# One-hot matrices by a comparison with one scalar per tile, in a graph network kernel

## The chip, the cores and the metric

One core of a Trainium2 chip runs the whole kernel. The metric is the device time of one execution in microseconds; of several executions the median counts. TensorE (PE) multiplies matrices, VectorE (DVE) and ScalarE (ACT) work on tiles, GpSimd (POOL) issues indirect DMAs, SyncE (SP) issues the plain ones.

## What is computed

The graph has 12,500 nodes with 128 features and 212,500 directed edges that are sorted by destination. The first layer averages over neighbours in both directions, the second is an attention layer over the edges:

```python
agg_s2d = _mean_aggregate(x[src], dst, n)
agg_d2s = _mean_aggregate(x[dst], src, n)
out = x @ W_self + b_self + (1.0 - ALPHA) * (agg_s2d @ W_s2d + b_s2d) + ALPHA * (agg_d2s @ W_d2s + b_d2s)
x = _layernorm(x + out)
...
scores = einsum('ehd,ehd->eh', q[src], k[tgt]) / sqrt(HD) + (curv @ Wc + bc)
probs = softmax of scores over the edges of one tgt
messages = (probs[:, :, None] * v[tgt]).reshape(scores.shape[0], -1)
out = jnp.zeros_like(x).at[src].add(messages)
out = out @ Wo + bo
x = x + out
x = layernorm(x + x + ffn(layernorm(x)))
```

## The kernel before

The edges are padded to 1664 tiles of 128, one edge per partition; four tiles are a quad (QUAD), four quads a turn (SLOTS = 4), so a stage over the edges has 104 turns. The nodes are 98 blocks (BLOCKS) of 128. Sums over edges are made on TensorE: a one-hot matrix (edge against node of a block) times the rows of the edges. A one-hot is a comparison of a row of numbers 0, 1, 2 ... (`iota`) with one number per edge.

Five stages follow one another, with a barrier between them. A short one makes tables. In each of the others POOL issues one indirect DMA per tile of 128 rows, in order:

- `stage_slots` (tiles p_): a counting sort of the edges by source block. `blocks_hot` (L641) makes the one-hot of the source blocks of a quad, 4 x 98 columns in bf16, from `iota_b` and `cols.block_b`, once per quad, two quads ahead. TensorE ranks the edges with it (L921 to L926), four SCALAR_TENSOR_TENSOR instructions at L979 pick each edge's rank, L988 makes the index, and POOL scatters the rows (L894, 1664 times). L962 makes another one-hot of 512 columns by a comparison of a loaded row with one scalar per partition.
- `stage_sums` (tiles a_): both sums of the first layer, and the node blocks. POOL gathers x rows (L1193) into `xs`, which has four quads of buffers. ACT makes the one-hot of the destinations. The sorted slots come back by plain DMAs of 9 tiles (L1131). For each group of three slot tiles (TRIPLE, six groups a turn) DVE makes `slot_hot` with one instruction of 3 x 128 columns (`slot_spread`, L1372), two groups ahead, TensorE multiplies (L1223), and DVE adds the three results to the block's sum (L1380, one after another, since they may be the same block). Before the adds DVE loads block numbers into registers (L524). DVE also adds the gathered sums (L1360, L1365) and does its share of one node block per turn (L191 to L205, L1384 to L1389). Slot work runs in turns 0 to 97, node blocks from turn 8 (FIRST_LAG) on.
- `stage_attention` (tiles b_): scores, softmax and messages; POOL gathers q rows (L1852).
- `stage_collect` (tiles d_): the messages are gathered in slot order (L2196, 108 turns of 16) and added up by source. `spread` (L2310) makes the one-hot of a quad, 4 x 128 columns, with one instruction (L2312), three quads ahead; TensorE multiplies (L2217), DVE adds (L2322). Node blocks of the second layer run from turn 11 on, and the output is stored.

The order on each engine is written out by hand. Every buffer has a semaphore for "filled" and one for "free"; POOL's `gather` waits for its index tile and for the sums of the quad that used the buffer before:

```python
            def gather(it, k):
                wait(pool, idx_set[k], it.after())
                wait(pool, summed[k], it.before())
```

Of the kernel before, what the change touches and what calls it, by code (L numbers as in the profile page):

```python
# [17 lines left out]
ALU = mybir.AluOpType  # L18
# [7 lines left out]
P = 128  # L26
# [3 lines left out]
D = 128  # L30
# [4 lines left out]
BLOCKS = -(-N_NODES // P)  # L35
# [5 lines left out]
QUAD = 4  # L41
QUADS = TILES // QUAD
SLOTS = 4
# [3 lines left out]
TRIPLE = 3  # L47
# [16 lines left out]
COLLECT_TURN = SLOTS * QUAD  # L64
# [69 lines left out]
def wait(eng, sem, value):  # L134

    if isinstance(value, Uses):
        value = value.value(sem)
    if isinstance(sem, Counted):
        sem = sem.sem
    if not (isinstance(value, int) and value <= 0):  # L140
        eng.wait_ge(sem, value)
# [8 lines left out]
def freed(sems, k, back, it, d=0, times=1):  # L150

    n = len(sems)
    return (sems[k - back], it.after(d, times)) if k >= back else (sems[k - back + n], it.before(d, times))
# [356 lines left out]
def quad_tiles(it, d, k, size=QUAD):  # L510

    t = it.q * (SLOTS * QUAD) + (d * SLOTS + k) * QUAD
    return slice(t, t + size) if isinstance(it.q, int) else bass.ds(t, size)


def quad_tile(it, d, k, u):

    t = it.q * (SLOTS * QUAD) + (d * SLOTS + k) * QUAD + u
    return slice(t, t + 1) if isinstance(it.q, int) else bass.ds(t, 1)
# [120 lines left out]

def blocks_hot(dve, sh, cols, to, it, d, k):  # L641

    return dve.tensor_tensor(to, sh.iota_b[:, None, 0:BLOCKS].to_broadcast([P, QUAD, BLOCKS]),
                             cols.block_b[:, quad_tiles(it, d, k), None].to_broadcast([P, QUAD, BLOCKS]),
                             ALU.is_equal)


def stage_places(nc, sh, cols, x, x_win):
# [190 lines left out]
def stage_slots(nc, sh, cols, x_win, attr_cols, w):  # L839

    with Scope(nc, "p_") as sc:
# [108 lines left out]
        def _(dve):  # L950
# [14 lines left out]
            def blocks(it, d, k):  # L965
                wait(dve, ranked[k], it.before(d))
                blocks_hot(dve, sh, cols, hot[:, k], it, d, k).then_inc(hot_set[k], 1)
# [90 lines left out]
def stage_sums(nc, sh, x, w, in_sum, out_sum):  # L1058
# [10 lines left out]
    with Scope(nc, "a_") as sc:  # L1069
        xs = sc.sb("xs", [P, SLOTS, QUAD, ROW])  # L1070
        gat_idx = sc.sb("gat_idx", [P, SLOTS, QUAD], I32)
        hot = sc.sb("hot", [P, 2, QUAD, P])
        dist = sc.sb("dist", [P, QUAD, P])
        ones = sc.sb("ones", [P, P])
        slots = sc.sb("slots", [P, 2, HALF_TURN, ROW])
        slot_hot = sc.sb("slot_hot", [P, 3, TRIPLE, P])
# [25 lines left out]
        idx_set, gathered, dist_set, hot_set, summed, low_added, sum_added = (sc.sem_each(n, SLOTS) for n in (  # L1102
            "idx_set", "gathered", "dist_set", "hot_set", "summed", "low_added", "sum_added"))
        slots_in, slots_kept = (sc.sem_each(n, 2) for n in ("slots_in", "slots_kept"))
        slot_hot_set, slot_summed = (sc.sem_each(n, GROUPS) for n in ("slot_hot_set", "slot_summed"))
# [245 lines left out]
        def _(dve):  # L1351
# [15 lines left out]
            def slot_spread(it, d, g):  # L1367
                h, u = g // per_half, g % per_half * TRIPLE
                if g % per_half == 0:
                    wait(dve, slots_in[h], it.after(d, 16))  # L1370
                wait(dve, *freed(slot_summed, g, 3, it, d))
                dve.tensor_tensor(slot_hot[:, g % 3], sh.iota[:, None, :].to_broadcast([P, TRIPLE, P]),  # L1372
                                  slots[:, h, u:u + TRIPLE, D + 1:D + 2].to_broadcast([P, TRIPLE, P]),
                                  ALU.is_equal).then_inc(slot_hot_set[g], 1)

            def slot_add(it, g, u, block):
                wait(dve, slot_summed[g], it.after())
# [18 lines left out]
            def slots_ahead(it, g, more):  # L1396
                d, gg = (g + 2) // GROUPS, (g + 2) % GROUPS
                if more or not d:
                    slot_spread(it, d, gg)
# [50 lines left out]
            for g in range(2):  # L1450
                slot_spread(Pass(dve, 0), 0, g)
# [621 lines left out]
def collect_tiles(it, d, k):  # L2073

    t = it.q * COLLECT_TURN + (d * SLOTS + k) * QUAD
    return slice(t, t + QUAD) if isinstance(it.q, int) else bass.ds(t, QUAD)


def run_collect_blocks(eng, turns, values, counts=(), dmas=(), several=()):

    def one(q, nodes, sums=True, loop=False):
        bp = BlockPass(eng, q, LAST_LAG, counts, dmas, several) if nodes else None
        turns(Pass(eng, q, **values) if loop else Pass(eng, q), bp, sums, not loop and q == COLLECT_TURNS - 1)
    one(0, False)
    with eng.Fori(1, LAST_LAG) as q:
        one(q, False, loop=True)
    for q in range(LAST_LAG, LAST_LAG + 4):
        one(q, True)  # L2090
    with eng.Fori(LAST_LAG + 4, COLLECT_TURNS - 1) as q:
        one(q, True, loop=True)
    one(COLLECT_TURNS - 1, True)
    for q in range(COLLECT_TURNS, BLOCKS + LAST_LAG + 3):
        one(q, True, sums=False)


def stage_collect(nc, sh, w, msg_sum, out):
# [10 lines left out]
    with Scope(nc, "d_") as sc:  # L2109
        rows = sc.sb("rows", [P, SLOTS, QUAD, D])  # L2110
        idx = sc.sb("idx", [P, SLOTS, QUAD], I32)
        hot = sc.sb("hot", [P, SLOTS, QUAD, P])
# [29 lines left out]
        idx_set, gathered, hot_set, summed = (sc.sem_each(n, SLOTS) for n in (  # L2142
            "idx_set", "gathered", "hot_set", "summed"))
# [160 lines left out]
        def _(dve):  # L2304
# [4 lines left out]

            def spread(it, d, k):  # L2310
                wait(dve, summed[k], it.before(d))
                dve.tensor_tensor(hot[:, k], sh.iota[:, None, :].to_broadcast([P, QUAD, P]),  # L2312
                                  sh.slot_low[:, collect_tiles(it, d, k), None].to_broadcast([P, QUAD, P]),
                                  ALU.is_equal).then_inc(hot_set[k], 1)

            def add(it, k):
                blocks = load_steps(nc, dve, sh.slot_block, collect_tiles(it, 0, k), BLOCKS - 1)
# [751 lines left out]
```

## Time and profile before

| | us |
|---|---|
| median of 3 runs | 8911.83 (8909.02 to 8912.19) |
| the profiled execution | 8895.11 |
| its span, first to last instruction | 8893.5 |
| POOL busy | 6563.7 |
| PE busy | 5630.9 |
| DVE busy | 5149.7 |
| ACT busy | 1932.5 |

The busy time of POOL is that of its indirect DMAs, some 970 ns each; between two of them lie 0.3 us of issue, which don't count as busy. The span of a DMA instruction on POOL is the time to issue it, not to move the data. "Idle before" is the idle time of the engine just before an instruction, and behind it what ended it; "issue" means that nothing in the profile ended it.

### The profile page before, as it was taken

Reading aid. Unit: us, or ns where it says so; the run is one execution under the profiler, and the core shown is the slowest. Engines: PE = TensorE matmul, PEld = TensorE weight load, DVE = VectorE, ACT = ScalarE, POOL = GpSimd, SP = SyncE. Lnnn points to the kernel's source line nnn. Section 1 sums busy time; section 2 is a strip of 40 time slices with the busy share of each in tenths; the row PEclk is TensorE's granted clock in tenths of the full one; section 3 lists DMA queues with packets and bytes.
Section 4 is the critical chain, followed back from the end, with each engine's and each line's share of the span. In section 5 each row is a group of like instructions: output and inputs, shape, how many; then the busy total and the mean of one; then the engine's idle time right before and its main releaser. Section 6 shows DMA issues by size and latency. Waiting matters only on the chain. (4 is left out here: it accounts for less than half of the span.)

```text
span 8893.5 us, 140317 instructions
## 1 busy us (share of the span) xinstructions
PE 5630.9 (63%) x27941; PEld 4749.7 (53%) x27942; DVE 5149.7 (58%) x17393; ACT 1932.5 (22%) x6326; POOL 6563.7 (74%) x6743
## 2 busy tenths in 40 slices
PE   3777777777467777777755555555554555555555
PEld 3776676767455655555534444344433455555454
DVE  5555555555555555555357767777673555555554
ACT  0111111111245555555411111111110111011111
POOL 2777777777677777777767777777767777777776
PEclk6667667666688898889677777778875555555666
DMA  7444454445344455545356666666652222222222
GB/s 190 132 132 132 132 133 132 132 132 133 100 124 134 132 135 135 134 135 134 99 128 157 155 156 158 159 157 156 158 144 53 57 58 58 57 58 58 58 58 50
DMA packets 1179160, 1052.56 MB, mean 118 GB/s; under 512 B 293988, under 2 KB 1016120, under 8 KB 1178312
## 3 DMA queue, kind: packets, MB, share of 16 engines
q1 hardware_dynamic: 963031, 601.02, 26.7%
q0 software_dynamic: 216064, 450.86, 19.3%
q8 instruction: 18, 0.29, 0.0%
q14 instruction: 47, 0.38, 0.0%
HBM read 762.42 MB, written 288.84 MB: 118 GB/s over the span
## 5 line engine op out<-in xcount | busy, mean ns | idle before, releaser
L2196 POOL DMA_INDIRECT d_rows<-messages,d_idx x1728 | 1678.8, 972 | 549.3 <-issue 478.1
L894 POOL DMA_INDIRECT slot_tab<-p_rows,p_slot_idx x1664 | 1634.9, 982 | 521.2 <-issue 435.1
L1852 POOL DMA_INDIRECT b_qs<-q_tab,b_gat_idx x1664 | 1626.3, 977 | 511.3 <-issue 451.7
L1193 POOL DMA_INDIRECT a_xs<-x,a_gat_idx x1664 | 1605.9, 965 | 534.3 <-issue 473.6
L2217 PE MATMUL d_sum_ps<-d_rows,d_hot 128*128 128x128 f32 x3456 | 813.3, 411 | 831.5 <-DMA d_rows<-messages,d_idx 730.1
L1870 PE MATMUL b_kv_ps<-b_win,b_hot_t 128*128 128x256 f32 x3328 | 1113.1, 504 | 170.8 <-DVE b_hot_t L1983 160.2
L2217 PEld LDWEIGHTS d_sum_ps<-d_rows,d_hot 128*128 128x128 f32 x3456 | 715.2, 306 | 918.6 <-DVE s_work L2322 470.8
L2322 DVE TENSOR_TENSOR s_work<-s_work,d_sum_ps 128x128 f32 x1728 | 495.5, 287 | 1001.0 <-PE d_sum_ps L2217 762.6
L1870 PEld LDWEIGHTS b_kv_ps<-b_win,b_hot_t 128*128 128x128 f32 x3328 | 849.2, 264 | 380.0 <-DVE b_hot_t L1983 181.8
L622 PE MATMUL p_curv_ps<-p_wc,p_attr_t 128*128 128x8 f32 x3328 | 605.4, 310 | 454.4 <-DVE p_curv L628 453.4
L622 PEld LDWEIGHTS p_curv_ps<-p_wc,p_attr_t 128*128 128x128 f32 x3328 | 589.1, 266 | 528.1 <-issue 525.2
L1223 PE MATMUL a_slot_ps<-a_slots,a_slot_hot 128*128 128x132 f32 x3528 | 600.0, 318 | 294.8 <-DVE a_slot_hot L1372 274.0
L1213 PE MATMUL a_sum_ps<-a_xs,a_hot 128*128 128x132 f32 x3328 | 604.9, 339 | 211.1 <-issue 186.6
L913 PE MATMUL p_xd_ps<-a_sums,p_hot_t 128*128 x3328 | 730.9, 390 | 0.0
L1223 PEld LDWEIGHTS a_slot_ps<-a_slots,a_slot_hot 128*128 128x128 f32 x3528 | 525.8, 223 | 347.0 <-DVE a_slot_hot L1372 325.5
L1213 PEld LDWEIGHTS a_sum_ps<-a_xs,a_hot 128*128 128x128 f32 x3328 | 538.7, 243 | 299.4 <-issue 255.1
L1372 DVE TENSOR_TENSOR a_slot_hot<-iota,a_slots 128x384 f32<-128x384 f32 x588 | 328.3, 558 | 633.2 <-issue 598.1
L913 PEld LDWEIGHTS p_xd_ps<-a_sums,p_hot_t 128*128 128x128 f32 x3328 | 648.9, 289 | 0.0
L1990 DVE TENSOR_TENSOR b_prod<-b_kv_ps,b_qs 128x512 f32<-128x512 f32 x416 | 287.6, 691 | 622.2 <-issue 338.0
L1912 ACT ACTIVATE b_vd<-b_kv_ps 128x512 f32<-128x512 f32 x416 | 248.4, 597 | 1703.7 <-DVE b_message L2013 1495.9
L988 DVE TENSOR_SCALAR p_slot_idx<-p_slot 128x4 int32<-128x4 f32 x416 | 77.5, 186 | 839.5 <-DMA slot_tab<-p_rows,p_slot_idx 839.3
L1380 DVE TENSOR_TENSOR a_sums<-a_sums,a_slot_ps 128x132 f32 x1764 | 509.9, 289 | 91.0 <-DVE a_sums L1380 67.3
(240 smaller groups left out, 8993.8 us busy)
## 6 DMA issues: line engine op xcount, KB each, us to landing
a_slots<-slot_tab SPq DMA_DIRECT2D x196, 594.0 KB
p_attr_t<-edge_attr SPq DMA_DIRECT2D x416, 256.0 KB, 2.9
messages<-b_message SPq DMA_DIRECT2D x416, 256.0 KB, 2.6
p_rel<-rel_rows SPq DMA_DIRECT2D x416, 128.0 KB, 3.5
b_rel<-rel_rows SPq DMA_DIRECT2D x416, 128.0 KB, 4.0
b_win<-kv_win SPq DMA_DIRECT2D x416, 128.0 KB, 3.9
d_rows<-messages,d_idx POOLq DMA_INDIRECT x1728, 2.6
slot_tab<-p_rows,p_slot_idx POOLq DMA_INDIRECT x1664
```

What stands on the lines that cost most here:

```text
L622: ins = pe.matmul(self.ps[:, u, :], self.attr_t[:, i, u, :], self.wc[:], start=True, stop=True)
L894: pool.indirect_dma_start(sh.slot_tab, bass.IndirectOffsetOnAxis(ap=slot_idx[:, k, u:u + 1], axis=0), rows[:, k, u, :], None).then_inc(sca ...
L913: ins = pe.matmul(xd_ps[k % 2][:, u, :], hot_t[:, k % 2, u * P:(u + 1) * P], x_win[:, bass.ds(half, 1), :], start=True, stop=True)
L1193: pool.indirect_dma_start(xs[:, k, u, 0:D], None, x, bass.IndirectOffsetOnAxis(ap=gat_idx[:, k, u:u + 1], axis=0)).then_inc(gathered[k], 16)
L1213: ins = pe.matmul(sum_ps[k % 2][:, 0:ROW], hot[:, k % 2, u, :], xs[:, k, u, :], start=(u == 0), stop=(u == QUAD - 1))
L1223: ins = pe.matmul(slot_ps[g % 3][:, u, :], slot_hot[:, g % 3, u, :], slots[:, g // per_half, g % per_half * TRIPLE + u, :], start=True, st ...
L1380: dve.tensor_tensor(to, to, slot_ps[g % 3][:, u, :], ALU.add).then_inc(slot_added[g * TRIPLE + u], 1)
L1852: pool.indirect_dma_start(qs[:, k % 4, u, :], None, sh.q_tab, bass.IndirectOffsetOnAxis(ap=gat_idx[:, k % 4, u:u + 1], axis=0)).then_inc(g ...
L1870: ins = pe.matmul(kv_ps[k % 2][:, u, :], hot_t[:, k % 2, u * P:(u + 1) * P], win[:, k % 4, :], start=True, stop=True)
L2196: pool.indirect_dma_start(rows[:, k, u, :], None, sh.messages, bass.IndirectOffsetOnAxis(ap=idx[:, k, u:u + 1], axis=0)).then_inc(gathered ...
L2217: ins = pe.matmul(sum_ps[k][:, u, :], hot[:, k, u, :], rows[:, k, u, :], start=True, stop=True)
L2322: dve.tensor_tensor(to, to, sum_ps[k][:, u, :], ALU.add).then_inc(added[k * QUAD + u].sem, 1)
```

## The change

Three one-hots are made by TENSOR_SCALAR instructions, one per tile, each of which compares `iota` with a scalar per partition, instead of one TENSOR_TENSOR for a whole group with both operands broadcast. In `stage_slots` four of 98 columns take the place of one of 392 (the scalars are now read from the f32 table `cols.block`), in `stage_sums` three of 128 that of one of 384, in `stage_collect` four of 128 that of one of 512. The last instruction of a group carries the semaphore increment, and all waits stay. A new helper gives the place of one tile in `stage_collect`.

```diff
 def blocks_hot(dve, sh, cols, to, it, d, k):
-    return dve.tensor_tensor(to, sh.iota_b[:, None, 0:BLOCKS].to_broadcast([P, QUAD, BLOCKS]),
-                             cols.block_b[:, quad_tiles(it, d, k), None].to_broadcast([P, QUAD, BLOCKS]),
-                             ALU.is_equal)
+    for u in range(QUAD):
+        ins = dve.tensor_scalar(to[:, u], sh.iota_b[:, 0:BLOCKS], cols.block[:, quad_tile(it, d, k, u)], None, ALU.is_equal)
+    return ins
...
                 wait(dve, *freed(slot_summed, g, 3, it, d))
-                dve.tensor_tensor(slot_hot[:, g % 3], sh.iota[:, None, :].to_broadcast([P, TRIPLE, P]),
-                                  slots[:, h, u:u + TRIPLE, D + 1:D + 2].to_broadcast([P, TRIPLE, P]),
-                                  ALU.is_equal).then_inc(slot_hot_set[g], 1)
+                for i in range(TRIPLE):
+                    ins = dve.tensor_scalar(slot_hot[:, g % 3, i], sh.iota[:], slots[:, h, u + i, D + 1:D + 2], None,
+                                            ALU.is_equal)
+                ins.then_inc(slot_hot_set[g], 1)
...
+def collect_tile(it, d, k, u):
+    t = it.q * COLLECT_TURN + (d * SLOTS + k) * QUAD + u
+    return slice(t, t + 1) if isinstance(it.q, int) else bass.ds(t, 1)
...
             def spread(it, d, k):
                 wait(dve, summed[k], it.before(d))
-                dve.tensor_tensor(hot[:, k], sh.iota[:, None, :].to_broadcast([P, QUAD, P]),
-                                  sh.slot_low[:, collect_tiles(it, d, k), None].to_broadcast([P, QUAD, P]),
-                                  ALU.is_equal).then_inc(hot_set[k], 1)
+                for u in range(QUAD):
+                    ins = dve.tensor_scalar(hot[:, k, u], sh.iota[:], sh.slot_low[:, collect_tile(it, d, k, u)], None,
+                                            ALU.is_equal)
+                ins.then_inc(hot_set[k], 1)
```

## Rows read from the trace of the kernel before

**Rows 1.** The page, busy time, share of the span and instructions of each engine

```profile
PE 5630.9 (63%) x27941; PEld 4749.7 (53%) x27942; DVE 5149.7 (58%) x17393; ACT 1932.5 (22%) x6326; POOL 6563.7 (74%) x6743
```

**Rows 2.** Groups by form, POOL: busy us, mean ns, idle before and its releasers

```profile
L2196 POOL DMA_INDIRECT d_rows<-messages,d_idx x1728 | 1678.8, 972 | 549.3 <-issue 478.1 <-DVE d_idx L2307 71.3
L894 POOL DMA_INDIRECT slot_tab<-p_rows,p_slot_idx x1664 | 1634.9, 982 | 521.2 <-issue 435.1 <-ACT p_rows L946 53.5 <-DVE p_slot_idx L988 32.3
...
L1193 POOL DMA_INDIRECT a_xs<-x,a_gat_idx x1664 | 1605.9, 965 | 534.3 <-issue 473.6 <-ACT a_gat_idx L1276 60.7
```

**Rows 3.** One line's instructions each: duration ns least/median/most, first and last start

```profile
L894 POOL DMA_INDIRECT slot_tab<-p_rows,p_slot_idx x1664: 954/958/1354, 162.0 to 2303.0; - x185
...
L1193 POOL DMA_INDIRECT a_xs<-x,a_gat_idx x1664: 940/944/1335, 2316.7 to 4443.2; - x185
...
L2196 POOL DMA_INDIRECT d_rows<-messages,d_idx x1728: 938/944/1485, 6648.0 to 8852.5; - x192
```

**Rows 4.** Groups, POOL, 4330 to 4440 us (end of stage a, no slot work)

```profile
L1193 POOL DMA_INDIRECT a_xs<-x,a_gat_idx x89 | 84.0, 944 | 27.1 <-issue 25.6 <-ACT a_gat_idx L1276 1.5
```

**Rows 5.** Timeline, stage a: start us, duration us, instruction

```profile
3522.67 0.55 DVE L1372 TENSOR_TENSOR a_slot_hot<-iota,a_slots 128x384 f32<-128x384 f32 x1
3522.82 1.22 POOL L1193 DMA_INDIRECT a_xs<-x,a_gat_idx  x1 [0.30 <-issue]
3523.14 0.28 DVE L1380 TENSOR_TENSOR a_sums<-a_sums,a_slot_ps 128x132 f32 x1
```

**Rows 6.** Groups by form, DVE: the three comparisons that the change touches

```profile
L1372 DVE TENSOR_TENSOR a_slot_hot<-iota,a_slots 128x384 f32<-128x384 f32 x588 | 328.3, 558 | 633.2 <-issue 598.1 <-DMA a_slots<-slot_tab 34.4
L2312 DVE TENSOR_TENSOR d_hot<-iota,slot_low 128x512 f32<-128x512 f32 x432 | 297.5, 689 | 0.0
...
L643 DVE TENSOR_TENSOR p_hot<-iota_b,e_block_b 128x392 bf16<-128x392 bf16 x416 | 234.4, 564 | 0.0
```

**Rows 7.** Groups by form, DVE: instructions with a scalar per partition

```profile
L979 DVE SCALAR_TENSOR_TENSOR p_junk<-iota,e_block,p_based 128x98 f32<-128x98 f32 x1664 | 437.2, 319 | 58.4 <-DVE e_base L975 0.2
...
L962 DVE TENSOR_SCALAR p_hot_t<-p_rel,lane 128x512 f32<-128x512 bf16 x416 | 216.3, 520 | 2.2
...
L205 DVE TENSOR_SCALAR d_normed<-d_x,d_norm_mean_var,d_norm_rstd 128x128 f32<-128x128 f32 x98 | 39.9, 407 | 3.6
...
L205 DVE TENSOR_SCALAR a_normed<-a_y_out,a_norm_mean_var,a_norm_rstd 128x128 f32<-128x128 f32 x98 | 34.0, 347 | 11.7
```

**Rows 8.** One line's instructions: duration ns least/median/most, first and last start

```profile
L962 DVE TENSOR_SCALAR p_hot_t<-p_rel,lane x416: 473/486/726, 157.2 to 2275.2; 128x512 f32<-128x512 bf16 x139
L205 DVE TENSOR_SCALAR a_normed<-a_y_out,a_norm_mean_var,a_norm_rstd x98: 345/346/419, 2551.5 to 4475.9; 128x128 f32<-128x128 f32 x98
```

**Rows 9.** Timeline, stage p: POOL's DMA and the DVE instructions behind its start

```profile
1000.63 0.95 POOL L894 DMA_INDIRECT slot_tab<-p_rows,p_slot_idx  x1 [0.30 <-issue]
1001.08 0.73 DVE L962 TENSOR_SCALAR p_hot_t<-p_rel,lane 128x512 f32<-128x512 bf16 x1
1001.73 0.17 DVE L628 TENSOR_TENSOR p_curv<-p_curv_ps,p_bc 128x32 f32<-128x32 f32 x1
```

**Rows 10.** Windows, stage a: start:end, length, busy of PE, PEld, DVE, ACT, POOL, clock, DMA

```profile
2560.00:4320.00 1760.00, 1266.01 (x7279) 1045.50 (x7279) 1038.69 (x3729) 900.46 (x3122) 1337.72 (x1386) 0.88 0.50 134
```

**Rows 11.** Waits of DVE, 2560 to 4320 us: us in total, times, longest

```profile
DVE a_sums L1360 <- PE a_sum_ps L1213: 21.5, 44, 1.6
DVE a_slot_hot L1372 <- DMA a_slots<-slot_tab: 10.9, 21, 1.1
```

**Rows 12.** Timeline, stage a: the first L1372 of two turns

```profile
3501.37 0.62 DVE L1372 TENSOR_TENSOR a_slot_hot<-iota,a_slots 128x384 f32<-128x384 f32 x1 [3.77 <-issue]
...
3521.99 0.56 DVE L1372 TENSOR_TENSOR a_slot_hot<-iota,a_slots 128x384 f32<-128x384 f32 x1 [3.71 <-issue]
```

**Rows 13.** Waits of DVE, 6900 to 8850 us (d) and 200 to 2250 us (p)

```profile
DVE s_work L2322 <- PE d_sum_ps L2217: 630.0, 295, 5.0
...
DVE p_slot_idx L988 <- DMA slot_tab<-p_rows,p_slot_idx: 813.8, 389, 3.9
```

## The prediction

> **What bounds the kernel now.** I read the page's busy line first, then the groups of instructions, then a short timeline in each stage, and last the waits by engine. GpSimd (POOL) is busiest, 6563.7 us of 8893.5 [rows 1]. Nearly all of that is four runs of indirect DMAs: the scatter at L894 in the slot stage (p), the gathers at L1193 (stage a, the sums), L1852 (stage b, attention) and L2196 (stage d, the collecting). Each is followed by 0.3 us of issue idle, and the waits of POOL hold little else [rows 2]. So the stages last as long as POOL needs for its list: a step is 0.944 + 27.1/89 = 1.249 us, and with 0.958 in p 1.263 [rows 3, 4].
>
> The reader should then compare mean with median: 982 against 958 ns in p, 965 against 944 in a, 972 against 944 in d [rows 2, 3]. Times the counts that is 40, 35 and 48 us. Something lengthens a few DMAs. In the last gathers of a, where no slot one-hot is made, the mean is 944, exactly the median [rows 4]. The timeline shows the cause: the L1372 comparison starts at 3522.67 and lasts 0.55 us; the DMA that starts inside it at 3522.82 takes 1.22 instead of 0.94, that is until 0.13 us before the comparison's end plus its own 0.94 [rows 5]. A DMA that starts while a VectorE (DVE) instruction with two SBUF tensor inputs runs is held until that one has read its last column.
> The Trainium skill says so too (SBUF — State Buffer, "Who interferes with whom"): an instruction with two SBUF inputs contends with a GpSimd instruction that reads SBUF. By that rule the trace agrees.
>
> **Part 1: what POOL gets back.** L1372 holds for its 384 columns, 0.40 us of its 558 ns; it is met by a DMA's start with a chance 0.40/1.25 and costs half of 0.40 then: 64 ns x 588 = 38 us, against 35 found, so all of a's excess is this line [rows 2, 3, 6]. L2312 holds 0.53 us: 114 ns x 432 = 49 us against the 48 found in d; I leave 4 of it to the three node additions with two inputs and give it 44. In p the same rule gives L643 (392 columns) 26 us, the 512-column TENSOR_SCALAR L962 11 and the short L979 some 7, 44 against the 40 found; L643 gets 24 [rows 2, 6, 7].
> What the new instructions cost POOL: each is a TENSOR_SCALAR of 128 columns (98 in p). The nearest row is L205 (128 columns, two per-partition scalars). If it reads two columns per step it holds for some 65 ns, and then costs 65 x 65 / (2 x 1249) = 2 ns per instruction: 3 us in d, 1 in p (shorter still). Bounds: nothing, and twice that. So POOL alone would gain 23 us in p, 34 in a and 42 in d.
>
> **Part 2: what DVE pays.** Price of one new instruction. Comparisons with two operands go at (689-558)/128 = 1.02 ns a column [rows 6]. L962 takes 486 ns for 512 columns with one scalar [rows 8], less than 512 x 1.02, so it goes at two columns a step: 262 + 224 fixed. For 128 columns: 65 + 214 to 224 = about 280 ns. Upper end: L205's 346 ns, or L979's 319 ns for 98 columns at one a step, which is 350 for 128 [rows 7, 8]. I take 280, since L962 is the same operation, types of output and scalar as here. An instruction's successor starts 0.08 us before its end (L1372: 0.55 long, next after 0.47; L962: 0.73 long, next after 0.65) [rows 5, 9], so three new ones occupy 3 x 0.20 = 0.60 us where L1372 occupied 0.475: +0.125 per triple. Per quad in d: 0.80 for 0.61; in p 4 x about 0.17 for 0.48.
> Beside that, this kind is itself held while POOL's DMA does a certain part: the L962 that starts 0.45 us behind a DMA's start lasts 0.73 instead of 0.486, until 0.69 us behind it [rows 8, 9]. The average is 520 against 486 for L962, 347 to 407 against 346 for L205 [rows 7, 8]: some 27 ns per instruction, 0.08 per triple, 0.11 per quad.
>
> Where it lies. In p DVE waits 813.8 us in 389 pieces for scatters to land, 2 us a quad [rows 13]; +0.3 us a quad is hidden there, and costs 0.3 x 416 = 125 us only if that cover were gone. In d DVE waits 630 us for TensorE in 1950 us, 6.6 us a turn of 16 gathers [rows 13]. The new spread also needs an address per instruction; the idle before L1372, in which 14 values are loaded, is 3.7 us [rows 12], 0.26 for one, and an address should not cost more. Three more are at most 0.8 us a quad, with 0.2 of occupancy and 0.1 of holding 4.4 us a turn: hidden, and three quads ahead; uncovered it would be 1.1 x 432 = 475 us.
> In a it is not hidden. From turn 8 to 97 (90 turns: slot work and node blocks together) 1386 DMAs take 1760 us, 20.32 us per 16 [rows 10]. In that stretch DVE's real waits are 21.5 us for TensorE and 10.9 for DMA, 0.37 us a turn [rows 11]. The large "issue" idle before L1372 is not slack: it is DVE's own sequencer loading block numbers into registers, and it is equally long in successive turns, 3.77 and 3.71 us [rows 12]. So DVE's own turn is about 20.0 us, level with POOL's 16 x 1.249 = 19.98. Six triples add 6 x 0.125 = 0.75 us and 6 x 0.08 = 0.48 (0.45, since POOL then issues less densely): 21.2 us. DVE becomes the pace of these turns: (21.2 - 20.32) x 90 = +79 us.
> Some is given back. POOL may run ahead: xs has four quads of buffers, 20 us of issue; I estimate that a quad and a half, some 8 us, is used now, since POOL never waits and DVE's adds are not far behind. So POOL gets about 12 us (bounds 0 and 16) further ahead, and in the last 6 turns, without slot work, DVE catches up and the stage ends with POOL's list. Turns 0 to 7 have DVE to spare and gain 2 us. Stage a: 79 - 12 - 2 = +65. What waits on the later DVE there: TensorE's slot sums (it waits for slot_hot_set), through them SyncE's next slots load, and POOL last, through summed.
> Every step that waits is otherwise as before: no wait, queue or DMA is added; the three increments come from the last instruction of a group.
>
> **Sum.** p -23, a +65, b 0, d -42: 0 us. Profiled execution: 8893.5 stays 8893 (8895.1 with what lies around it). The median of the runs, 8911.8, is 17 us above it, so I forecast 8912. About 0.2% (18 us) is what a measurement can tell from no change.
> Bounds of the likeliest case: an instruction every 0.19 us and half the holding make the turn 20.9 and the total -24; one every 0.21 and holding of 0.6 a turn make it 21.55, total about +35. Its own range is 8885 to 8955.
>
> **Rivals.**
> (1) DVE's turn in a has slack that the waits don't show (register loads that overlap the comparisons). Then POOL stays the bound everywhere: -23 - 34 - 42 = -99, 8813 us. Against it: each L1372's successor starts 0.47 us later, as its length demands, and not by the sequencer. Chance 0.15.
> (2) Slower: the new instruction takes one column a step, 0.27 us apart. Place: the 90 turns of a; price 6 x (0.81 - 0.475) = 2.0 us a turn, 22.0 us: +151 - 12 - 2 - 23 - 42 = +72, 8984 us. It decides from a spacing of about 0.21 us on. For it L205's and L979's lengths; against it L962's. Chance 0.12.
> (3) A DMA is held over the whole length of each new instruction, 0.28 us, not its columns alone: 0.28 x 0.28 / 2.5 = 31 ns, x 3392 in p and d = 106 us, so 65 - 68 + 106 = +103, 9015 us. L205 (346 ns) runs 98 + 98 times in a, yet L1372 alone accounts for a's excess. Chance 0.05.
> The Trainium skill's rule for this rival (SBUF — State Buffer, "SBUF: two separate sides", its warning on DVE and DMA): a VectorE instruction in a two-port mode keeps GpSimd from writing descriptors while it runs. It speaks against this change. Here L205 shows no such hold of a DMA, and L962 shows the other order, POOL first and DVE held; the sum does not need the rule.
> (4) Something unseen, either way: 0.08.
>
> **How the numbers follow.** The forecast case has 0.60; inside it the total falls below -18 us with 0.2, above +18 with 0.27, the rest between. Faster: 0.12 + 0.15 + 0.04 = 0.31. Slower: 0.16 + 0.12 + 0.05 + 0.02 = 0.35. Within 0.2%: 0.34. The range leaves out rival 1 (and 3) and takes in rival 2: 8860 to 8990.
>
> **What would show it.** Right: L894, L1193 and L2196 with means within 15 ns of their medians; L2312's and L1372's successors near 280 ns; POOL in a waiting for the index (ACT) or TensorE for over 0.3 us in the 90 turns, at some 21.2 us a turn, and DVE without waits there; stages p and d shorter by 23 and 42 us. Wrong: no longer waits of POOL in a (rival 1), instructions of 345 ns or more (rival 2), means of L894 and L2196 no lower than now (rival 3).

## The result, and the profile after

| kernel | median us | runs, us | ratio to before |
|---|---|---|---|
| before | 8912.2 | 8909.0 to 8918.4 | |
| after | 8866.9 | 8861.0 to 8883.5 | 0.9952 [0.994, 0.9964] |

The change takes 45 us off, where the forecast was none. The profiled execution of after took 8861.6 us, its span is 8859.9, against 8893.5 before.

The page of after, busy time of each engine:

```profile
PE 5652.0 (64%) x27941; PEld 4772.6 (54%) x27942; DVE 5410.0 (61%) x21113; ACT 1934.2 (22%) x6326; POOL 6492.9 (73%) x6743
```

VectorE works 260 us more than in [rows 1], GpSimd 71 us less. Groups of after by form, GpSimd: busy us, mean ns, idle before with what ended it.

```profile
L2203 POOL DMA_INDIRECT d_rows<-messages,d_idx x1728 | 1640.0, 949 | 550.1 <-issue 490.7 <-DVE d_idx L2314 59.4
L1853 POOL DMA_INDIRECT b_qs<-q_tab,b_gat_idx x1664 | 1632.1, 981 | 511.7 <-issue 444.6 <-DVE b_gat_idx L1978 67.1
L894 POOL DMA_INDIRECT slot_tab<-p_rows,p_slot_idx x1664 | 1623.5, 976 | 520.8 <-issue 434.6 <-DVE p_slot_idx L988 46.8 <-ACT p_rows L946 39.0
L1193 POOL DMA_INDIRECT a_xs<-x,a_gat_idx x1664 | 1579.5, 949 | 569.5 <-issue 498.1 <-ACT a_gat_idx L1276 71.4
```

The same four DMAs of after one by one: duration least/median/most in ns, first and last start.

```profile
L894 POOL DMA_INDIRECT slot_tab<-p_rows,p_slot_idx x1664: 955/962/1281, 163.1 to 2292.1; - x185
L1193 POOL DMA_INDIRECT a_xs<-x,a_gat_idx x1664: 942/947/1067, 2305.9 to 4441.1; - x185
L1853 POOL DMA_INDIRECT b_qs<-q_tab,b_gat_idx x1664: 943/947/1483, 4490.0 to 6628.3; - x185
L2203 POOL DMA_INDIRECT d_rows<-messages,d_idx x1728: 943/947/1127, 6651.7 to 8818.3; - x192
```

Against [rows 2, 3] the reader should see three things. In a and d the gap between mean and median, 21 and 28 ns before, is 2 ns: the held DMAs are all but gone, and the longest one has fallen from 1335 and 1485 ns to 1067 and 1127. In p the gap is 14 ns, from 24. And the idle time in front of L1193 has grown from 534.3 to 569.5 us, while that in front of the other DMAs is as it was: the gain in a has turned into waits. That the held DMAs are those that start inside a comparison can be counted in the traces. In a of before, 162 gathers are over 15 ns longer than the median; 153 of them start inside an L1372, which carry the whole of the stage's 35 us above the median, and by the mean they are held until 127 ns before the end of that comparison.

From the starts and durations: p lasts 12 us less, a 9 us more, d 38 us less (b 6 more, see the last section); together the 34 us between the spans.

Groups of after by form, VectorE: the three new comparisons, then the add that shows TensorE's lag in d.

```profile
L1373 DVE TENSOR_SCALAR a_slot_hot<-iota,a_slots 128x128 f32<-128x128 f32 x1764 | 417.8, 307 | 609.1 <-issue 589.7 <-DMA a_slots<-slot_tab 19.0
L2320 DVE TENSOR_SCALAR d_hot<-iota,slot_low 128x128 f32<-128x128 f32 x1728 | 391.3, 308 | 0.0
L644 DVE TENSOR_SCALAR p_hot<-iota_b,e_block 128x98 bf16<-128x98 bf16 x1664 | 315.2, 278 | 0.0
...
L2330 DVE TENSOR_TENSOR s_work<-s_work,d_sum_ps 128x128 f32 x1728 | 495.9, 287 | 859.0 <-PE d_sum_ps L2224 582.6
```

Together they are busy for 264 us more than the three lines of [rows 6], about all that VectorE's total has grown by. In d it still waits 583 us for TensorE, so the cover there held. The waits in a, 2560 to 4300 us, of after: us in total, times, longest.

```profile
POOL a_xs L1193 <- issue: 412.5, 1288, 2.1
POOL a_xs L1193 <- ACT a_gat_idx L1276: 35.8, 73, 2.6
...
DVE a_slot_hot L1373 <- issue: 518.3, 338, 3.9
...
DVE a_slot_hot L1373 <- DMA a_slots<-slot_tab: 3.6, 5, 1.0
...
DVE a_sums L1360 <- PE a_sum_ps L1213: 0.7, 1, 0.7
```

GpSimd now waits up to 2.6 us for an index or a buffer; in this stretch of before no wait of it was over 0.3 us. VectorE has lost its real waits (0.7 and 3.6 us, where [rows 11] had 21.5 and 10.9): it is the pace, as forecast, but a slight one.

How slight is seen in two windows of a. Columns as in [rows 10], the count of POOL being that of the gathers. Before:

```profile
2560.00:2900.00 340.00, 245.44 (x1400) 202.88 (x1400) 200.16 (x721) 173.50 (x602) 258.45 (x268) 0.88 0.50 134
3260.00:4300.00 1040.00, 745.50 (x4311) 613.79 (x4310) 614.60 (x2209) 532.70 (x1846) 790.17 (x820) 0.89 0.50 134
```

After:

```profile
2560.00:2900.00 340.00, 242.25 (x1398) 200.07 (x1398) 208.56 (x905) 172.25 (x597) 257.35 (x272) 0.87 0.50 134
3260.00:4300.00 1040.00, 740.74 (x4251) 612.73 (x4251) 641.25 (x2782) 527.15 (x1826) 769.87 (x811) 0.87 0.49 132
```

Sixteen gathers took 16 x 340/268 = 20.30 us at first and 20.29 later; after the change 20.0 at first, while GpSimd still had free buffers to run ahead into, and then 16 x 1040/811 = 20.52. The forecast had 21.2.

### The profile page after: what moved, and what is told of

Same layout as the page of the kernel before. It is cut to its first block and busy times, and to the rows that moved or that the text cites. A ratio compares the mean times of both kernels' runs of the same rounds, so it can differ in the third digit from the quotient of the medians.

```text
span 8859.9 us, 145363 instructions
## 1 busy us (share of the span) xinstructions
PE 5652.0 (64%) x27941; PEld 4772.6 (54%) x27942; DVE 5410.0 (61%) x21113; ACT 1934.2 (22%) x6326; POOL 6492.9 (73%) x6743
## 5 line engine op out<-in xcount | busy, mean ns | idle before, releaser
L2203 POOL DMA_INDIRECT d_rows<-messages,d_idx x1728 | 1640.0, 949 | 550.1 <-issue 490.7
L894 POOL DMA_INDIRECT slot_tab<-p_rows,p_slot_idx x1664 | 1623.5, 976 | 520.8 <-issue 434.6
L1193 POOL DMA_INDIRECT a_xs<-x,a_gat_idx x1664 | 1579.5, 949 | 569.5 <-issue 498.1
L2224 PE MATMUL d_sum_ps<-d_rows,d_hot 128*128 128x128 f32 x3456 | 781.8, 399 | 831.9 <-DMA d_rows<-messages,d_idx 549.0
L1871 PE MATMUL b_kv_ps<-b_win,b_hot_t 128*128 128x256 f32 x3328 | 1134.6, 512 | 148.5 <-DVE b_hot_t L1984 138.1
L2224 PEld LDWEIGHTS d_sum_ps<-d_rows,d_hot 128*128 128x128 f32 x3456 | 688.7, 296 | 915.3 <-DVE s_work L2330 529.9
L1871 PEld LDWEIGHTS b_kv_ps<-b_win,b_hot_t 128*128 128x128 f32 x3328 | 872.6, 271 | 362.8 <-DVE b_hot_t L1984 155.9
L1223 PE MATMUL a_slot_ps<-a_slots,a_slot_hot 128*128 128x132 f32 x3528 | 626.3, 323 | 493.5 <-DVE a_slot_hot L1373 471.4
L1373 DVE TENSOR_SCALAR a_slot_hot<-iota,a_slots 128x128 f32<-128x128 f32 x1764 | 417.8, 307 | 609.1 <-issue 589.7
L1213 PE MATMUL a_sum_ps<-a_xs,a_hot 128*128 128x132 f32 x3328 | 582.5, 332 | 60.7 <-issue 54.4
L1381 DVE TENSOR_TENSOR a_sums<-a_sums,a_slot_ps 128x132 f32 x1764 | 509.0, 289 | 90.9 <-DVE a_sums L1381 66.1
```

The source lines that it names most:

```text
L894: pool.indirect_dma_start(sh.slot_tab, bass.IndirectOffsetOnAxis(ap=slot_idx[:, k, u:u + 1], axis=0), rows[:, k, u, :], None).then_inc(sca ...
L1193: pool.indirect_dma_start(xs[:, k, u, 0:D], None, x, bass.IndirectOffsetOnAxis(ap=gat_idx[:, k, u:u + 1], axis=0)).then_inc(gathered[k], 16)
L1213: ins = pe.matmul(sum_ps[k % 2][:, 0:ROW], hot[:, k % 2, u, :], xs[:, k, u, :], start=(u == 0), stop=(u == QUAD - 1))
L1223: ins = pe.matmul(slot_ps[g % 3][:, u, :], slot_hot[:, g % 3, u, :], slots[:, g // per_half, g % per_half * TRIPLE + u, :], start=True, st ...
L1381: dve.tensor_tensor(to, to, slot_ps[g % 3][:, u, :], ALU.add).then_inc(slot_added[g * TRIPLE + u], 1)
L1871: ins = pe.matmul(kv_ps[k % 2][:, u, :], hot_t[:, k % 2, u * P:(u + 1) * P], win[:, k % 4, :], start=True, stop=True)
```

## The experiments

Two theories stand against each other. **Pace:** the change frees GpSimd in all four stages and VectorE takes the gain away in a, by its instructions' issue time; then p and d alone beat the whole change, and a kernel that shortens VectorE's turn in a gets a's gain too. **Hardly any pace:** the held DMAs of a weren't what set its time; then relief for VectorE brings nothing. For the hold itself, its cost by length squared stands against one by something in the comparison's kind. All ratios are to before on the same chip.

| run | median us | before | ratio [95%] | p, a, b, d: us |
|---|---|---|---|---|
| (before) | 8912.2 | | | 2142, 2127, 2133, 2206 |
| (after) | 8866.9 | 8912.2 | 0.9952 [0.994, 0.9964] | 2130, 2136, 2139, 2168 |
| e1_only_a | 8916.6 | 8911.6 | 1.0006 [0.9997, 1.0015] | 2160, 2141, 2136, 2207 |
| e2_only_d | 8872.8 | 8911.6 | 0.9953 [0.994, 0.9967] | 2161, 2132, 2136, 2172 |
| e3_only_p | 8873.9 | 8911.6 | 0.9958 [0.9944, 0.9971] | 2124, 2126, 2132, 2206 |
| e4_p_and_d | 8838.7 | 8911.6 | 0.9919 [0.9905, 0.9932] | 2123, 2126, 2129, 2169 |
| e5_whole_again | 8849.6 | 8903.8 | 0.9935 [0.9922, 0.9949] | 2124, 2131, 2140, 2163 |
| e6_split_tensor_tensor | 8877.7 | 8903.8 | 0.9972 [0.9961, 0.9984] | 2128, 2155, 2134, 2170 |
| e7_short_adds_in_a | 8839.2 | 8903.8 | 0.9931 [0.9917, 0.9944] | 2120, 2132, 2132, 2163 |
| e8_p_d_split_messages | 8815.4 | 8903.8 | 0.9901 [0.9886, 0.9917] | 2123, 2126, 2110, 2163 |
| e9_move_only | 8901.6 | 8904.3 | 0.9999 [0.999, 1.0008] | 2150, 2127, 2133, 2206 |
| e10_whole_moved | 8801.4 | 8904.3 | 0.9885 [0.987, 0.99] | 2121, 2097, 2133, 2163 |
| e11_moved_split_messages | 8785.5 | 8904.3 | 0.9867 [0.9852, 0.9882] | 2124, 2097, 2109, 2169 |
| e12_and_halved_expansions | 8759.1 | 8904.3 | 0.9837 [0.9823, 0.985] | 2115, 2097, 2096, 2164 |

The last column is the time from the start of the first of a stage's indirect DMAs to the end of its last, in the profiled execution.

**One part at a time.** Each run has only that part of the diff shown ahead of the prediction: a the L1372 group, d the L2312 group, p `blocks_hot`, and p with d.

> Only the slot one-hots of stage a are made by scalar comparisons. Theory (VectorE becomes the pace of the 90 full turns of stage a): turns of about 20.56 us there, GpSimd waiting for some 35 us beyond its wait at the start, DMAs of stage a at their median, stage a from 2127 to about 2136 us; whole kernel +5 to +12 us against before. Rival (GpSimd stays the pace, and the held DMAs are what the change removes): stage a 34 us shorter, whole kernel -34 us. Rival (the profiled difference of stage a is chance): no change in either.

> Only the one-hots of the collecting stage are changed. Theory (a DMA that starts within a comparison with two SBUF inputs is held to its end): excess of the DMAs of L2196's gather over their median from 48 to under 6 us, stage d 40 to 44 us shorter, kernel -40 us. Rival (the gain of the whole change has another source, or comes from the shorter sum chain): excess stays above 30 us while the stage gets shorter, or no gain.

> Only the block one-hots of the slot stage are changed. Theory: excess of the scatters from 41 to about 20 us (what is left belongs to L962 and L979), stage p 18 to 22 us shorter if the median scatter stays 958 ns, 12 us if it is 962 ns again as in the changed kernel. Rival (the longer median belongs to this part): median 962 here and 958 in the runs that leave p alone.

> The change without its part in stage a. Theory: p and d gain some 60 us together and stage a keeps its 2127 us, so 8850 to 8860 us, 8 to 10 us under the whole change. If GpSimd's base step is 3 ns longer for any changed kernel: 8865. Rival (GpSimd is the pace in a): 25 to 35 us slower than the whole change.

Part d alone gives 39 us and part p 38; both together 73, about their sum (some 60 had been expected of the pair). Part a alone costs 5 us, which its interval does not tell from none. Without a, p and d together (0.9919) clearly beat the first measurement of the whole change (0.9952). Against the second one (0.9935, below) the intervals overlap. Part a brings no gain, then, while the forecast loss of 65 us is not there either. Two expectations missed: stage d of e2_only_d is 34 us shorter in the trace, not 40 to 44, with 8 us left above the median; and the longer medians have nothing to do with part p, since e3_only_p has 958 ns and the two runs that leave p alone have 962. The window of e1_only_a:

```profile
3260.00:4300.00 1040.00, 757.95 (x4229) 627.25 (x4229) 639.88 (x2779) 523.71 (x1816) 765.95 (x807) 0.84 0.48 132
```

807 gathers are 20.62 us a turn, the same slight pace as in after.

**The whole change once more, and the hold's law.** e5_whole_again is the changed kernel. e6_split_tensor_tensor splits as finely but keeps the old kind of instruction, with two SBUF operands:

```diff
-    for u in range(QUAD):
-        ins = dve.tensor_scalar(to[:, u], sh.iota_b[:, 0:BLOCKS], cols.block[:, quad_tile(it, d, k, u)], None, ALU.is_equal)
+    for u in range(QUAD):
+        ins = dve.tensor_tensor(to[:, u], sh.iota_b[:, 0:BLOCKS],
+                                cols.block_b[:, quad_tile(it, d, k, u)].to_broadcast([P, BLOCKS]), ALU.is_equal)
```

and so in a and d.

> The whole change again, on the same chip as the next ones. If the parts add up as measured so far (slot stage -38, collecting stage -39, stage a +5): some 8845 us. If the first measurement holds: 8867 us, and the part in stage a costs 28 us beside the others instead of 5.

> The same groups are split into one instruction per tile, but each stays a comparison of two SBUF operands. Theory (a DMA that starts inside such an instruction is held to its end, so the cost goes with the square of the length): excess of the gathers in d from 48 to 12 to 16 us, in p from 41 to 53 down to some 25 to 30, and stage a again paced by VectorE (three of 0.206 us spacing for 0.475: turn about 20.65 us): kernel -30 to -50 us. Rival (the gain comes from the kind of instruction, which leaves the second input free): excess in d and p as before, kernel +10 us or more.

Groups of e6_split_tensor_tensor by form, GpSimd and then VectorE, and its window in a:

```profile
L2204 POOL DMA_INDIRECT d_rows<-messages,d_idx x1728 | 1643.4, 951 | 549.5 <-issue 487.9 <-DVE d_idx L2315 61.6
...
L1194 POOL DMA_INDIRECT a_xs<-x,a_gat_idx x1664 | 1577.8, 948 | 590.4 <-issue 491.2 <-ACT a_gat_idx L1277 99.3
...
L1374 DVE TENSOR_TENSOR a_slot_hot<-iota,a_slots 128x128 f32<-128x128 f32 x1764 | 411.0, 287 | 619.2 <-issue 591.5 <-DMA a_slots<-slot_tab 27.3
```

```profile
3260.00:4300.00 1040.00, 770.17 (x4197) 633.37 (x4196) 639.02 (x2749) 519.48 (x1800) 759.18 (x801) 0.83 0.48 131
```

The mean of d's gathers falls from 972 to 951 ns with the kind of instruction unchanged, and the sum of what lies above the median from 48 to 12 us. Of that the gathers that start inside the comparison had 44 us and now have 9; the rest belongs to additions of nodes that nobody changed. Four instructions of a quarter of the columns hold four times 1/16 as much, so a square law asks for 11. The split does most of the work, then, and the scalar operand the rest (3 us of the comparison left in after). For VectorE the scalar form isn't dearer: 287 ns here and 281 unheld there, and the turn of e6_split_tensor_tensor, 16 x 1040/801 = 20.77 us, is longer than that of after. Stage a pays for it with 2155 us, and so the kernel gains 26 us, where 30 to 50 had been expected.

**Is it the busy time of VectorE?** e7_short_adds_in_a is the whole change, with the adds of TensorE's sums at L1360 and L1365 cut to 4 of their 132 columns; it leaves the sums of incoming edges of stage a incomplete.

```diff
-                to = in_sum[0:HALF, bass.ds(low, 1), :].rearrange("p o c -> p (o c)")
-                dve.tensor_tensor(to, to, sum_ps[k % 2][0:HALF, 0:ROW], ALU.add)
+                to = in_sum[0:HALF, bass.ds(low, 1), 0:4].rearrange("p o c -> p (o c)")
+                dve.tensor_tensor(to, to, sum_ps[k % 2][0:HALF, 0:4], ALU.add)
```

> The whole change, but the two additions of the gathered sums in stage a (L1360, L1365) take 4 of their 132 columns, so the sums of the incoming edges are left incomplete. It takes 8 x 0.13 = 1.06 us a turn from VectorE and nothing from GpSimd. Theory (VectorE is the pace of the full turns of stage a under the change): turns of 20.0 to 20.1 us, no waits of GpSimd after the first turns, stage a some 35 us shorter than in the whole change (2100 us). Rival (TensorE or ScalarE, or the DMAs of the slots, set that pace): stage a stays at about 2136 us with the waits of GpSimd in place.

This missed. A window, and a stretch of VectorE's timeline of e7_short_adds_in_a (start us, us):

```profile
3260.00:4300.00 1040.00, 729.52 (x4275) 606.60 (x4275) 592.23 (x2800) 527.28 (x1828) 770.20 (x814) 0.89 0.49 133
```

```profile
3712.41 0.29 DVE L1381 TENSOR_TENSOR a_sums<-a_sums,a_slot_ps 128x132 f32 x1 [0.22 <-DVE a_sums L1381]
3712.63 0.15 DVE L1360 TENSOR_TENSOR a_sums<-a_sums,a_sum_ps 64x4 f32 x1
3712.93 0.29 DVE L1381 TENSOR_TENSOR a_sums<-a_sums,a_slot_ps 128x132 f32 x1
3713.25 0.16 DVE L1365 TENSOR_TENSOR a_sums<-a_sums,a_sum_ps 64x4 f32 x1
3713.45 0.29 DVE L1381 TENSOR_TENSOR a_sums<-a_sums,a_slot_ps 128x132 f32 x1
3714.34 0.73 DVE L1373 TENSOR_SCALAR a_slot_hot<-iota,a_slots 128x128 f32<-128x128 f32 x3 [0.61 <-issue]
```

VectorE is some 50 us less busy in that window than after (592 against 641), yet makes the same turn, 814 gathers or 20.44 us, as e5_whole_again:

```profile
3260.00:4300.00 1040.00, 731.64 (x4263) 605.09 (x4264) 643.87 (x2799) 529.72 (x1836) 770.73 (x814) 0.88 0.49 133
```

The same place of after, and the waits in a of e7_short_adds_in_a, 2560 to 4300 us:

```profile
3705.03 0.28 DVE L1360 TENSOR_TENSOR a_sums<-a_sums,a_sum_ps 64x132 f32 x1
3705.33 0.29 DVE L1381 TENSOR_TENSOR a_sums<-a_sums,a_slot_ps 128x132 f32 x1
3705.65 0.30 DVE L1365 TENSOR_TENSOR a_sums<-a_sums,a_sum_ps 64x132 f32 x1
3705.98 0.29 DVE L1381 TENSOR_TENSOR a_sums<-a_sums,a_slot_ps 128x132 f32 x1
3706.75 0.68 DVE L1373 TENSOR_SCALAR a_slot_hot<-iota,a_slots 128x128 f32<-128x128 f32 x3 [0.48 <-issue]
```

```profile
DVE a_slot_hot L1373 <- issue: 545.7, 341, 3.9
DVE a_sums L1381 <- DVE a_sums L1381: 80.6, 409, 0.2
```

Around L1360 nothing is won: the two L1381 are 0.52 us apart with the short add between them and 0.22 + 0.30 us with the full one, each waiting for the one before. Around L1365 the next L1381 does come sooner, after 0.52 us (3712.93 to 3713.45) instead of 0.65. But the comparison behind it does not: it starts 1.41 us after the L1381 at 3712.93, and 1.42 us after the one at 3705.33. The load of the next block numbers (L524) begins in both kernels 0.64 us after that L1381, in the mean of all 170 such places, however soon the last add has started. What the adds give back returns as idle time, 545.7 us of issue where after had 518.3, and 80.6 where it had 54.3. What has to be shortened is the thread of issue, that is what VectorE's sequencer does one thing after another (waits, issues, register loads), and not the sum of the busy times.

**Shortening that thread.** In the code `slot_blocks` loads block numbers into VectorE's registers, four times a turn, and only then does `slots_ahead` issue the comparisons. In the trace of after such a load takes 0.73 us for three numbers and about 1.5 for six. The move puts the comparisons first, so that the datapath works while the registers are loaded:

```diff
                     if slot_work:
-                        blocks = slot_blocks(it, k)
                         slots_ahead(it, g, more)
+                        blocks = slot_blocks(it, k)
```

> The kernel before, but in stage a the group comparison stands ahead of the register loads of block numbers instead of behind them, so VectorE's datapath compares while its sequencer loads (0.73 to 1.4 us each). Theory (VectorE's turn before is 19.8 us of its own, GpSimd's is the bound): VectorE's waits grow by about 1.5 us a turn, the held DMAs stay (excess 30 to 38 us), stage a 2120 to 2130 us, kernel within 10 us of before. Rival (VectorE set the pace of stage a already before the change): stage a 20 us or more shorter.

> The whole change with the same move: the three scalar comparisons of the first group of each step stand ahead of the register loads. It takes up to 4 x 0.59 = 2.4 us a turn from VectorE's thread. Theory (the change made VectorE the pace of stage a by its thread of issue, register loads and comparisons): GpSimd's waits fall from 49 to about 15 us, turns of 20.0 to 20.1 us, stage a 2131 down to 2097 to 2103 us, kernel some 30 us under the whole change (8817 to 8825). Rival (another engine or the slot DMAs set that pace): waits stay above 40 us and stage a at 2130.

Waits of e9_move_only in a, 2560 to 4300 us:

```profile
DVE a_sums L1360 <- PE a_sum_ps L1213: 101.9, 147, 1.8
...
DVE a_slot_hot L1372 <- DMA a_slots<-slot_tab: 13.1, 19, 1.9
```

Waits and a window of e10_whole_moved:

```profile
POOL a_xs L1193 <- issue: 399.5, 1311, 0.3
POOL a_xs L1193 <- ACT a_gat_idx L1276: 24.4, 80, 0.3
...
DVE a_sums L1360 <- PE a_sum_ps L1213: 57.3, 86, 4.2
```

```profile
3260.00:4300.00 1040.00, 772.18 (x4317) 644.35 (x4316) 659.74 (x2818) 539.83 (x1868) 786.69 (x831) 0.85 0.49 134
```

Alone the move does nothing for the time (0.9999): VectorE waits 80 us longer for TensorE than in [rows 11] (some 0.9 us a turn, where 1.5 had been expected) and nobody needs the time, because held DMAs set the pace. With the change it is worth some 45 us of the median (ratio 0.9885 against 0.9935), where 30 had been expected. 34 of them are stage a's in the traces (2131 to 2097 us), and 7 are b's, which the move does not touch. GpSimd's waits in a are at 0.3 us again, 16 gathers take 16 x 1040/831 = 20.02 us, and a takes 2097 us, 30 less than before. That is the pair that settles the first question. The change frees GpSimd in a as well, and VectorE's thread of issue kept the gain from showing: the same move brings nothing without the change, and nothing else differs between e5_whole_again and e10_whole_moved.

**The same hold elsewhere.** Stage b, which the change does not touch, has the largest gap of all in after, 981 against 947 ns. e8_p_d_split_messages and e11_moved_split_messages split the message product there, on top of e4_p_and_d and e10_whole_moved:

```diff
-                dve.tensor_tensor(message[:, k % 4].rearrange("p u (h c) -> p u h c", c=HEAD_D),
+                for i in range(QUAD):
+                    ins = dve.tensor_tensor(message[:, k % 4, i].rearrange("p (h c) -> p h c", c=HEAD_D),
```

and e12_and_halved_expansions makes, in p and b, the 512-column TENSOR_SCALAR of L962 and its like in b in two halves:

```diff
-                dve.tensor_scalar(hot_t[:, k % 2, :], rel[:, k, :], sh.lane[:], None, ALU.is_equal)\
+                for i in range(2):
+                    part = slice(i * 2 * P, (i + 1) * 2 * P)
+                    ins = dve.tensor_scalar(hot_t[:, k % 2, part], rel[:, k, part], sh.lane[:], None, ALU.is_equal)
```

> The change without its part in stage a, and the product that makes the messages in stage b (L2013, 512 columns with two SBUF inputs, 0.53 us) as four products of 128 columns. Theory of the square: the excess of the gathers in b from 52 to 55 us down to 20 to 25, b 30 us shorter, kernel 8805 to 8812 us. Rival (VectorE or TensorE become the pace in b, since 4 x 0.21 takes the place of 0.60 us per quad): excess falls but GpSimd waits, and the kernel stays at 8838 us or above.

> As the one before, and the message product of stage b as four products of 128 columns. Expected from the parts: stage b 2110 instead of 2132 to 2140 us, kernel 8790 to 8802 us, 110 us under before. Rival (the parts do not add up, GpSimd finds other holds): 8815 or more.

> As the one before, and the 512-column comparisons L962 and L1983 in two halves each. The square of the length halves their part of the excess (13 us in p, 7 in b): excess in p from 21 to about 15, in b down by 3 to 4, kernel 8 to 10 us less, unless the one more instruction per quad makes VectorE the pace in b (waits of GpSimd there).

Groups by form of e8_p_d_split_messages:

```profile
L1852 POOL DMA_INDIRECT b_qs<-q_tab,b_gat_idx x1664 | 1603.6, 964 | 511.2 <-issue 456.1 <-DVE b_gat_idx L1977 55.1
...
L2014 DVE TENSOR_TENSOR b_message<-b_vd,b_probs 128x128 f32<-128x128 f32 x1664 | 370.4, 283 | 6.2 <-issue 6.1
```

Groups by form of e12_and_halved_expansions:

```profile
L894 POOL DMA_INDIRECT slot_tab<-p_rows,p_slot_idx x1664 | 1608.2, 966 | 521.4 <-issue 440.9 <-DVE p_slot_idx L990 47.6 <-ACT p_rows L946 32.6
L1855 POOL DMA_INDIRECT b_qs<-q_tab,b_gat_idx x1664 | 1588.4, 955 | 511.7 <-issue 462.5 <-DVE b_gat_idx L1980 49.2
```

The mean of b's gathers falls to 964 and then 955 ns. Splitting the product costs VectorE 86 us more of busy time (370.4 against 284.5) and takes 23 us off b in the trace (2133 to 2110), where 30 had been expected. The count of gathers by the instruction that they start in shows why. The product had 43.4 us of b's excess in before and has 20.7 in e8_p_d_split_messages, where a quarter would be 11. Of its 151 held gathers 119 are held to 0.13 us before the end of their own piece, 11.4 us in all, just that quarter; the other 32 wait for the next piece of 128 columns as well, up to 357 ns, and make 9.3 us. Pieces with two SBUF operands that follow each other closely can so hold a DMA one after another. In d of e6_split_tensor_tensor only one gather of 121 was held beyond its own piece.

Halving the expansions brought 26 us by the medians, where 8 to 10 had been expected: from e11 to e12 b lost 13 us, p 9 and d 5. Only p's is what the halving was meant for. There the share of L962 falls from 13.9 to 4.6 us, while L979's grows from 6.5 to 9.1. In b the halved comparison itself has 9.5 us, not less than the 8.7 before, and the share of the unchanged product falls from 19.6 to 8.4; d is unchanged code. Those two moved because fewer DMAs happened to start inside an instruction that holds them, which no run was made to control. At 8759.1 us, 0.9837 [0.9823, 0.985], e12_and_halved_expansions beats both kernels.

## Why the prediction was wrong where it was

**What bounds the kernel, and the hold: right.** GpSimd's lists set all the stages but a, and the DMAs above their median were held ones: in the trace of before those that start inside L1372, L2312 and L643 have 35.5, 44.3 and 24.2 us of excess, where the prediction charged 35, 44 and 24. In d the forecast was 42 us; the traces show 38 and the median of e2_only_d 39. In a the means fell to 949, 947 and 946 ns, within 3 of the medians, so GpSimd did get its 34 back, if not in time. The Trainium skill says that an instruction with two SBUF inputs contends with GpSimd's reads (SBUF — State Buffer, "Who interferes with whom"). By that rule the trace agrees, and the runs add the size: in d 512 columns cost 44 us for 432 instructions, 103 ns each; 128 columns in e6_split_tensor_tensor 9 us for 1728, 5 ns each.

**Part p, a term that was too small: its size was taken from one execution.** Forecast -23. The medians give -38 [-50, -26] for e3_only_p. The 982 ns of [rows 2] is the lowest mean that p has without its change: it is 987 in e9_move_only and 994 in e1_only_a and e2_only_d, while with the change, and L962 whole, it is 970 to 976 in every run. Between executions with a median of 958, p shortened by 18 to 26 us (2142 and 2150 to 2124), between those with 962 by 31 (2161 to 2130). So 23 is inside what the traces show, and under the median's answer. What differs is how many scatters start inside the one comparison of 392 columns that the change replaces: 83 were held there in before, 104 in e9_move_only, 124 in e2_only_d and 143 in e1_only_a, for 24, 31, 35 and 40 us, while L962 and L979 together had 13 to 19 in all four. The excess that [rows 2] gave was the least of the four. Why the starts fall so differently from one execution to the next is open.

**Part a, the term that failed.** The direction held: VectorE became the pace of the turns, its waits went away, GpSimd ran ahead on its buffers and then waited up to 2.6 us. The price was wrong. Two terms of "20.0 + 0.75 + 0.45 = 21.2 us":

- *0.45 us for being held.* The row it was built on is right: a TENSOR_SCALAR that meets a certain part of a DMA is longer (307 ns in the mean against a median of 281, 26 ns where 27 were forecast). But in a row of short ones little of that is passed on. VectorE's timeline of after:

```profile
3702.28 0.88 DVE L1373 TENSOR_SCALAR a_slot_hot<-iota,a_slots 128x128 f32<-128x128 f32 x3 [3.73 <-issue]
3702.87 0.29 DVE L1381 TENSOR_TENSOR a_sums<-a_sums,a_slot_ps 128x132 f32 x1
3703.07 0.67 DVE L1373 TENSOR_SCALAR a_slot_hot<-iota,a_slots 128x128 f32<-128x128 f32 x3
3703.66 0.28 DVE L1381 TENSOR_TENSOR a_sums<-a_sums,a_slot_ps 128x132 f32 x1
```

  In the first group an instruction is held, and the group ends 0.88 us after its start instead of 0.67; the add behind them starts after 0.59 us in both. Over the stage the mean of that distance, worked out from the starts, is 605 ns and that of triples without an instruction of 300 ns or more 594; of the 350 triples with one, 217 let the next add start within 600 ns and the others delay it. That is 0.01 us a triple and 0.06 a turn in place of 0.08 and 0.45. The prediction had seen holding only at the end of a lone L962, where the next one did come late [rows 9], and carried that over.

- *20.0 us for VectorE's own turn.* It was 20.32 less the real waits of 0.37. But what the profile calls issue idle before the comparison had some give: 533.7 us before and 518.3 after in 1740 us, 0.11 us a turn less once VectorE was late.

  With both: 20.31 - 0.37 - 0.11 + 6 x (0.594 - 0.475) + 0.06 = 20.6 us; measured 20.52. Against 20.3 before that is some +20 us in 90 turns; with the 12 and 2 us given back as forecast, about +6. The trace has +9 (2127 to 2136), and e1_only_a +5 [-3, +13] by the medians. The spacing itself was right: 0.20 us was forecast, 0.594/3 found, and 281 ns of length for a forecast of 280.

**Sum.** -38 + 5 - 39 = -72 by the runs of one part each, where -23 + 65 - 42 = 0 was forecast. The whole change gave 45 and 54 us, so part a beside the others costs 19 to 28 us and not 5. The traces show only 5 to 11 us for it in a (2126 in e4_p_and_d, 2131 and 2136 with it). In after there are also 3 ns on every DMA (last section), and in e5_whole_again b, which no part touches, took 2140 us and in e4_p_and_d 2129; why is open. The steps of the prediction that failed are thus two terms: stage a, priced at +65 us and measured at 5 to 11, and p, priced at -23 and measured at -38.

**The rivals.** Rival 1 (slack, GpSimd stays the bound in a) would have shown no wait over 0.3 us there; that is what e10_whole_moved shows, at 8801 us, near the 8813 worked out for it, but not the change as it stands. Rival 2 fell with the 281 ns. Rival 3 would have lifted the means of L894 and L2203 by 31 ns, and they fell. The Trainium skill's warning for that rival (SBUF — State Buffer, "SBUF: two separate sides") speaks of descriptors that wait while VectorE works in a two-port mode. Whether these comparisons run in that mode no run shows; they take (486-281)/384 = 0.53 ns a column, where those with two operands take 1.02. The trace agrees in that a DMA is held by them too: in a of after 72 gathers that start inside an L1373 are held to 0.13 us before its end, 120 ns at most. All gathers that start there have 4.5 us of excess for 1764 instructions, 2.6 ns each: the 2 ns of the forecast, and not the 31 of the rival.

## What to carry to other kernels

Where an engine with indirect DMAs is the bound, compare mean and median of those DMAs; here the gap was time lent to long VectorE instructions, those with two SBUF operands above all, and for an instruction by itself its price grows with the square of its length. So split them. Prefer pieces with one scalar per partition, since pieces with two SBUF operands back to back hold some DMAs through two of them (20.7 us left of 43.4 in b, where a quarter was expected). Then look at whether VectorE has the issue time for the pieces: it is read from distances between starts along its own thread (with dependent instructions and register loads), not from busy time and not from the lengths of held instructions. If it has none, put the comparisons ahead of the register loads: that move was worth nothing by itself and 34 us of stage a once the DMAs were no longer held. Take the size of a gap from more than one execution: for one unchanged stage it was 41 to 54 us.

## What had not been expected of the hardware

- A held short instruction mostly lets those behind it start on time: 0.88 us for three instead of 0.67, and the next add after 0.59 us in both; so in 217 of 350 such triples.
- A DMA can be held by two pieces in a row: up to 357 ns behind pieces of 283 ns in e8_p_d_split_messages.
- Register loads leave VectorE's datapath free. With comparisons issued ahead of them, its turn in a fell from the 20.44 us of e5_whole_again (814 gathers in the same window) to no more than 20.02.
- The median of the indirect DMAs differs a little between executions, for all of one: 944 ns in before, e6_split_tensor_tensor and e10_whole_moved, 947 in after and e1_only_a (958 and 962 for the scatters). Over 6720 DMAs that is some 22 us; b, which nobody changed, was 6 us longer in after (2133 to 2139). The cause is open.
- Two L1381 that follow each other are 0.52 us apart, whether the L1360 between them has 132 columns or 4. With L1365 between them they are 0.65 us apart with 132 columns and 0.52 with 4 (0.55 in the mean), and the comparison behind starts no sooner.
